# GNN stack on eight cores: the GCN bias as a rank-24 product, tanh read from PSUM with a scale, and new order lists

## The diff under test

The bias leaves VectorE. Since tanh(dinv * y + b) = tanh(dinv * (y + b / dinv)), the term b * (deg * dinv) is added in PSUM, by one product per graph with 24 contraction rows ahead of the fp32 ones of `agg`: 3 rows for each of 8 graphs, which hold deg * dinv split into high and low parts, masked to the graph at hand, against rows of the split bias. `agg_b` goes away; `tanh` reads PSUM with dinv as its scale, one instruction per graph in place of one per group, and writes V. New on VectorE are `degree_roots` and `bias_rows`, and a masked copy of 24 x 1024 at the end of `wa_cols`; new on TensorE is one transpose at the end of `wa_product`. The bias load shrinks from 128 to 24 partitions. All four order lists are new; TensorE gets a tenth warm-up product.

```diff
 PE_ORDER
-    warm:0 warm:1 warm:2 warm:3 warm:4 S_product:0 warm:5 warm:6 warm:7 D_rows:0 S_product:1 px:0 D_rows:1 warm:8
-    ha:0 px:1 hb:0 g_sum ha:1 ya:0 yb:0 S_product:2 b_sum hb:1 D_rows:2 S_product:3 ss:0 px:2 D_rows:3 qk_product
-    ha:2 wa_product hb:2 px:3 ya:1 py:0 ha:3 yb:1 ss:1 hb:3 ya:2 py:1 x1T:0 yb:2 ss:2 ya:3 x1T:1 wh:0 py:2 yb:3 ss:3
-    wh1_rows:0 wh:1 x1T:2 py:3 wh1_rows:1 hp:0 wh:2 x1T:3 wh1_rows:2 hp:1 wh:3 nx:0 wh1_rows:3 hp:2 agg:0 nx:1 hp:3
-    agg:1 nx:2 agg:2 nx:3 z:0 x3T:0 agg:3 u:0 x3T:1 z:1 x3T:2 wrows:0 z:2 u:1 u:2 wrows:1 p_sum:0 v:0 p_sum:1
-    wrows:2 x3T:3 z:3 v:1 u:3 p_sum:2 v:2 wrows:3 v:3 p_sum:3
+    warm:0 warm:1 warm:2 warm:3 warm:4 warm:5 S_product:0 warm:6 warm:7 S_product:1 D_rows:0 px:0 warm:8 D_rows:1
+    warm:9 ha:0 px:1 hb:0 ha:1 g_sum hb:1 ya:0 S_product:2 yb:0 b_sum ss:0 D_rows:2 S_product:3 px:2 qk_product ha:2
+    hb:2 D_rows:3 ya:1 px:3 yb:1 ss:1 wa_product py:0 ya:2 yb:2 py:1 ha:3 x1T:0 hb:3 ss:2 wh:0 ya:3 py:2 x1T:1
+    wh1_rows:0 yb:3 ss:3 wh:1 x1T:2 wh1_rows:1 py:3 hp:0 wh:2 wh1_rows:2 x1T:3 hp:1 wh:3 nx:0 wh1_rows:3 hp:2 agg:0
+    nx:1 hp:3 agg:1 nx:2 z:0 x3T:0 agg:2 nx:3 u:0 agg:3 x3T:1 z:1 x3T:2 wrows:0 z:2 u:1 u:2 wrows:1 p_sum:0 v:0
+    p_sum:1 wrows:2 x3T:3 z:3 v:1 u:3 p_sum:2 v:2 wrows:3 v:3 p_sum:3
 DVE_ORDER (first part)
-    const mask_of:0 HT_of:0 B_inv:0 HTB_dve:0 weights_of:0 HT_of:1 B_inv:1 HTB_dve:1 D_inv:0 D_inv:1 px_scaled
-    PT_first PT_of:1 W1_low g_parts px_low:1 HT_of:2 weights_of:1 B_inv:2 W2_center b_parts b2_halved HT_of:3
+    const HT_of:0 weights_of:0 B_inv:0 HTB_dve:0 HT_of:1 B_inv:1 HTB_dve:1 D_inv:0 D_inv:1 px_scaled PT_of:1
+    PT_first W1_low px_low:1 g_parts weights_of:1 HT_of:2 HT_of:3 B_inv:2 W2_center B_inv:3 b_parts D_inv:2
+    r_high_a:1 PT_of:2 D_inv:3 px_low:2 degrees r_low_a:1 b2_halved r_high_b:1 bias_rows PT_of:3 h_var:0 r_high_a:2
+    degree_roots r_low_a:2 y_of:0 h_var:1 px_low:3 r_high_b:2 y_of:1 v0:0 wa_cols norm0:0 v0:1 r_high_a:3 r_low_a:3
...
+            def wa_product():           # behind the old products
+                pe.wait_ge(s_roots, 3)
+                nc.tensor.transpose(ps[0:3 * NGRAPH, SPARE, ROOTS:ROOTS + N],
+                                    root_parts[:].rearrange("p j c -> p (j c)").bitcast(fp32), ident[:]).then_inc(s_wamm, 1)
...
             def agg(g):
+                pe.wait_ge(l_gcn, 16)
+                pe.wait_ge(s_bias, 5)
                 pe.wait_ge(s_fthi[2], done(g))
-                pe.wait_ge(l_gcn, 16)
-                for q in range(G):
-                    plain_product(graph_rows(g, q), lambda k: FTP[:, g, k, q, :],
-                                  lambda k: raw_gcn[:, k, :]).then_inc(s_agg, 1)
+                for q in range(G):
+                    mm(graph_rows(g, q), root_rows(g * G + q), bias_parts, start=True, stop=False)
+                for q in range(G):
+                    for k in range(KD):
+                        last = mm(graph_rows(g, q), FTP[:, g, k, q, :], raw_gcn[:, k, :], start=False, stop=k == KD - 1)
+                    last.then_inc(s_agg, 1)
...
+                T.tensor_tensor(roots, ps[0:3 * NGRAPH, SPARE, ROOTS:ROOTS + N].unsqueeze(1).to_broadcast([3 * NGRAPH, NGRAPH, N]),
+                                own_rows[:].unsqueeze(2).to_broadcast([3 * NGRAPH, NGRAPH, N]), ALU.mult).then_inc(s_wa, 1)
+            def degree_roots():         # root = deg * dinv, split: two 128x16 or smaller operations more
...
+            def bias_rows():            # two sums over the identity, three operations of 24x256
...
-            def agg_b(g):
-                dve.wait_ge(l_gcnb, 16)
-                dve.wait_ge(s_dinv, 1)
-                for q in range(G):
-                    dve.wait_ge(s_agg, each(g, q))
-                    T.scalar_tensor_tensor(V[:, g, q, :], graph_rows(g, q), dinv[:, g, q:q + 1], gcnb_row[:],
-                                           ALU.mult, ALU.add).then_inc(s_aggb, 1)
...
             def tanh(g):
-                act.wait_ge(s_aggb, done(g, G))
-                A(V[:, g, :, :], V[:, g, :, :], ACT.Tanh).then_inc(s_th, G)
+                for q in range(G):
+                    act.wait_ge(s_agg, each(g, q))
+                    A(V[:, g, q, :], graph_rows(g, q), ACT.Tanh, scale=dinv[:, g, q:q + 1]).then_inc(s_th, 1)
```

More of the change, by code:

```diff
@@ L14 @@
+    nx:1 hp:3 agg:1 nx:2 z:0 x3T:0 agg:2 nx:3 u:0 agg:3 x3T:1 z:1 x3T:2 wrows:0 z:2 u:1 u:2 wrows:1 p_sum:0 v:0
+    p_sum:1 wrows:2 x3T:3 z:3 v:1 u:3 p_sum:2 v:2 wrows:3 v:3 p_sum:3
 """
 DVE_ORDER = """
-    const mask_of:0 HT_of:0 B_inv:0 HTB_dve:0 weights_of:0 HT_of:1 B_inv:1 HTB_dve:1 D_inv:0 D_inv:1 px_scaled
-    PT_first PT_of:1 W1_low g_parts px_low:1 HT_of:2 weights_of:1 B_inv:2 W2_center b_parts b2_halved HT_of:3
-    B_inv:3 D_inv:2 PT_of:2 D_inv:3 degrees px_low:2 r_high_a:1 h_var:0 PT_of:3 r_high_b:1 wa_cols y_of:0 r_low_a:1
@@ new lines @@
+    PT_first W1_low px_low:1 g_parts weights_of:1 HT_of:2 HT_of:3 B_inv:2 W2_center B_inv:3 b_parts D_inv:2
+    r_high_a:1 PT_of:2 D_inv:3 px_low:2 degrees r_low_a:1 b2_halved r_high_b:1 bias_rows PT_of:3 h_var:0 r_high_a:2
+    degree_roots r_low_a:2 y_of:0 h_var:1 px_low:3 r_high_b:2 y_of:1 v0:0 wa_cols norm0:0 v0:1 r_high_a:3 r_low_a:3
+    h_var:2 r_high_b:3 mask_of:0 norm0:1 y_of:2 v0:2 e_mask:0 mask_of:1 h_var:3 e_rec:0 smask_cols norm0:2 y_of:3
+    v0:3 e_mask:1 v1_pos:0 norm0:3 e_rec:1 v1:0 e_mask:2 norm1:0 v1_pos:1 e_rec:2 v1:1 e_mask:3 v1_pos:2 norm1:1
@@ L24 @@
+    e_rec:3 v1:2 v2_stat:0 norm1:2 v1_pos:3 norm2:0 v1:3 norm1:3 x3_low:0 v2_stat:1 v2_stat:2 norm2:1 norm2:2 uz:0
+    x3_low:1 v2_stat:3 x3_low:2 w_max:0 uz:1 norm2:3 w_max:1 uz:2 p_of:0 v3:0 x3_low:3 w_max:2 p_of:1 norm3:0 v3:1
     uz:3 p_of:2 norm3:1 w_max:3 v3:2 p_of:3 v3:3 norm3:2 norm3:3
@@ L26 @@
 ACT_ORDER = """
[L27 to L31, removed]
@@ L32 @@
-    score_of:3 h_exp:2 e_exp:3 norm1:1 wh_scaled:3 nx_copy:1 h_exp:3 norm1:2 tanh:0 nx_copy:2 tanh:1 norm1:3 norm2:0
-    nx_copy:3 tanh:2 x3_high:0 z_of:0 norm2:1 norm2:2 x3_high:1 tanh:3 z_of:1 x3_high:2 e_col:0 z_of:2 e_col:1
-    norm2:3 adjTm_of:3 x3_high:3 z_of:3 e_col:2 norm3:0 norm3:1 e_col:3 norm3:2
+    table S_of:0 S_of:1 D_row_copy W1_high r_a:0 px_high:1 r_b:0 r_sq:0 r_b:1 r_a:1 W2_high r_sq:1 S_of:2 beta_row
+    S_of:3 px_high:2 uv_raw adjTm_of:0 r_a:2 h_mean2:0 r_b:2 px_high:3 r_sq:2 h_mean2:1 norm0:0 adjTm_of:1 r_a:3
@@ new lines @@
+    x1_copy:0 UV_high r_b:3 h_mean2:2 wh_cols:0 r_sq:3 norm0:1 ATd_of:0 adjTm_of:2 x1_copy:1 score_of:0 e_exp:0
+    h_mean2:3 norm0:2 wh_scaled:0 wh_cols:1 ATd_of:1 x1_copy:2 ATd_of:2 ATd_of:3 score_of:1 h_exp:0 e_exp:1
+    wh_cols:2 norm0:3 wh_scaled:1 x1_copy:3 score_of:2 h_exp:1 e_exp:2 norm1:0 wh_cols:3 wh_scaled:2 nx_copy:0
+    score_of:3 h_exp:2 e_exp:3 norm1:1 tanh:0 wh_scaled:3 nx_copy:1 h_exp:3 norm1:2 tanh:1 norm2:0 nx_copy:2
+    x3_high:0 z_of:0 norm1:3 tanh:2 nx_copy:3 norm2:1 tanh:3 norm2:2 x3_high:1 z_of:1 x3_high:2 z_of:2 adjTm_of:3
@@ L35 @@
+    e_col:0 e_col:1 norm2:3 x3_high:3 z_of:3 norm3:0 e_col:2 norm3:1 e_col:3 norm3:2
 """
 POOL_ORDER = """
-    identity AT_of:0 HTB_of:2 sq_sum:0 HTB_of:3 W2_low xb_of:0 h_rstd:0 sq_sum:1 deg_rsqrt xb_of:1 r_low_b:1
-    sq_sum:2 scale0:0 h_rstd:1 r_low_b:2 AT_of:1 xb_of:2 scale0:1 r_low_b:3 h_rstd:2 sq_sum:3 xb_of:3 scale0:2
-    h_rstd:3 UV_low scale0:3 scale1:0 scale1:1 scale1:2 v2:0 scale1:3 scale2:0 v2:1 v2:2 scale2:1 scale2:2 v2:3
+    identity HTB_of:2 sq_sum:0 HTB_of:3 sq_sum:1 W2_low deg_rsqrt xb_of:0 r_low_b:1 AT_of:0 h_rstd:0 xb_of:1
@@ L40 @@
+    h_rstd:1 r_low_b:2 xb_of:2 scale0:0 sq_sum:2 scale0:1 xb_of:3 h_rstd:2 r_low_b:3 sq_sum:3 scale0:2 h_rstd:3
+    AT_of:1 UV_low scale0:3 scale1:0 scale1:1 v2:0 scale1:2 scale2:0 scale1:3 v2:1 v2:2 scale2:1 scale2:2 v2:3
     scale2:3 scale3:0 scale3:1 scale3:2 scale3:3
@@ L115, in gnn_stack_kernel @@
         b2_half = sb("b2_half", [N, D])
-        gcnb_row = sb("gcnb_row", [N, D])
+        gcnb_row = sb("gcnb_row", [3 * NGRAPH, D])
+        own_rows = sb("own_rows", [3 * NGRAPH, NGRAPH])
+        low_row = sb("low_row", [3 * NGRAPH, 1])
+        root = sb("root", [N, NGRAPH])
+        root_parts = sb("root_parts", [N, NGRAPH, 3], f32r)
         a_sb = sb("a_sb", [N, KD, 2])
@@ L210, in w_rows_of, with root_rows @@
             return rows_of(g, 1)[:, :, 0:N]
+        ROOTS = WA + 2 * KD
+        idle = [R[s][0:3 * NGRAPH, 0, :, :, :].rearrange("p k q n -> p (k q n)") for s in range(2)]
+        roots = idle[0].rearrange("p (j n) -> p j n", n=N)
+        bias_hi, bias_parts = idle[1][:, 0:D], idle[1][:, D:2 * D]
+        def root_rows(j):
+            return roots[:, j, :]
         def hidden_rows(g, m):
@@ L228, in gnn_stack_kernel @@
         s_stored = sem("s_stored")
-        s_ones, s_zero, s_ident, s_const = sem("s_ones"), sem("s_zero"), sem("s_ident"), sem("s_const")
+        s_ones, s_ident, s_const = sem("s_ones"), sem("s_ident"), sem("s_const")
         s_w1hi, s_w1lo = sem("s_w1hi"), sem("s_w1lo")
@@ L269, in gnn_stack_kernel @@
```

(46 more changed lines are left out.)

## What the kernel has to compute

```python
x = layernorm(x + hypergraph(x, adj, W1, b1, gamma, beta, W2, b2))   # hidden width 512
x = layernorm(x + gat(x, adj, W, a))
x = layernorm(x + gcn(x, adj, W, b))
x = layernorm(x + attention(x, adj, nodemask, Wqk, Wv))

def gcn(inputs, adj, W, b):
    A = maximum(adj != 0, eye)
    deg = A.sum(-1)
    dinv = rsqrt(deg)
    norm = dinv[:, :, None] * A * dinv[:, None, :]
    return tanh(norm @ (inputs @ W) + b)
```

## Baseline

| | |
|---|---|
| median of 3 runs | 106.31 us (105.86 to 106.86) |
| the profiled execution's own time | 105.67 us |
| its span on the slowest core (4) | 103.2 us (the others 99.7 to 101.6) |
| TensorE | 90.8 us busy (88%), 582 matmuls |
| VectorE | 75.1 us (73%), 274 instructions |
| ScalarE | 56.5 us (55%), 142 |
| GpSimd | 55.9 us (54%), 104 |
| chain that ended last | GpSimd 33%, VectorE 19%, TensorE 12%, DMA 11%, ScalarE 10%, issue 7% |

### Its profile

How to read it: one execution, slowest core, us unless ns; L and a number is a source line. 1 busy time by engine, 2 the same in 40 slices (tenths; PEclk the granted TensorE clock), 3 DMA queues, 4 the chain that set the end, 5 groups by cost and what they waited for, 6 DMA issues and landing times.

```text
span 103.2 us, 1896 instructions; the slowest of 8 cores (99.7 to 103.2 us)
## 1 busy us (share of the span) xinstructions
PE 90.8 (88%) x582; PEld 81.2 (79%) x582; DVE 75.1 (73%) x274; ACT 56.5 (55%) x142; POOL 55.9 (54%) x104
## 2 busy tenths in 40 slices
PE   5998982999999999899999999998899999999200
PEld 4788861989999999799896869887789889999200
DVE  1584709992477667972666979899689888999970
ACT  5016156008986761844939999995574763643020
POOL 2020000725959999999999622434979254134450
PEclk9999999999999999999999999999999999999965
DMA  2889998983000000000000000000000000004214
GB/s 79 122 211 111 238 267 141 190 287 100 0 0 0 0 0 10 0 0 0 0 10 0 0 0 0 3 0 0 0 0 0 6 0 0 0 6 102 102 61 142
DMA packets 5017, 5.64 MB, mean 55 GB/s; under 512 B 1168, under 2 KB 3728, under 8 KB 5008
## 3 DMA queue, kind: packets, MB, share of 16 engines
q1 hardware_dynamic: 5008, 5.52, 22.7%
HBM read 4.47 MB, written 1.05 MB: 54 GB/s over the span
## 4 chain that ended last, share of the span: by engine, by line
POOL 33%; DVE 19%; PE 12%; DMA 11%; ACT 10%; issue 7%; SPq 3%; POOLq 1%; DVEq 0%; ACTq 0%
DMA raw_w<-in_w_t 11%; POOL rstd L1080 6%; DVE bn L725 4%; POOL r_lo L1023 4%; POOL VY L1055 4%; POOL xb L1050 4%; PE ps L473 3%; PE ps L346 3%; POOL VY L1100 2%; DVE VY L841 2%; DVE X L744 2%; POOL vare L1076 2%; POOL dinv L1044 2%; ACT VY L973 2%; PE ps L389 2%
## 5 line engine op out<-in xcount | busy, mean ns | idle before, releaser
L987 ACT ACTIVATE X<-VY,nmr,rstd 128x256 f32<-128x256 f32 x15 | 9.0, 602 | 10.9 <-POOL nmr L1083 10.9
L1076 POOL TENSOR_TENSOR vare<-mv,eps 128x2 f32<-128x2 f32 x15 | 3.6, 237 | 16.6 <-DVE mv L729 16.6
L725 DVE BATCH_NORM_STATS2 bn<-VY 128x6 f32<-128x256 f32 x32 | 12.0, 414 | 0.4 <-POOL VY L1100 0.4
L1080 POOL TENSOR_TENSOR rstd<-vare,neg_half 128x2 f32<-128x2 f32 x15 | 10.5, 701 | 0.0
L922 ACT ACTIVATE r<-ps,b_sb 128x256 f32<-128x256 f32 x16 | 6.7, 473 | 6.7 <-PE ps L352 3.4
L744 DVE TENSOR_SCALAR X<-VY,mv,rstd 128x256 f32<-128x256 f32 x17 | 6.9, 407 | 3.7 <-POOL rstd L1080 3.0
L346 PE MATMUL ps<-wuv_hi,FT_hi 128*128 128x256 f32 x32 | 9.6, 299 | 0.0
L346 PE MATMUL ps<-wuv_hi,FT_lo 128*128 128x256 f32 x32 | 9.0, 281 | 0.0
L346 PE MATMUL ps<-wuv_lo,FT_hi 128*128 128x256 f32 x32 | 9.0, 281 | 0.0
L1032 POOL TENSOR_TENSOR HTB<-HT,Binv 128x256 f32<-128x256 f32 x2 | 1.2, 614 | 14.2 <-DVE Binv L659 14.2
L882 ACT ACTIVATE S<-ps 128x256 f32<-128x256 f32 x4 | 1.5, 384 | 12.8 <-PE ps L405 12.8
(11 more groups left out here) (144 smaller groups left out, 292.9 us busy)
## 6 DMA issues: line engine op xcount, KB each, us to landing
raw_w<-in_w_t SPq DMA_DIRECT2D x2, 512.0 KB, 9.3
out_x<-X SPq DMA_DIRECT2D x3, 256.0 KB, 2.6
adj_run<-in_adj_t SPq DMA_DIRECT2D x2, 256.0 KB, 7.3
X<-in_x SPq DMA_DIRECT2D x2, 256.0 KB, 7.8
X<-in_x SPq DMA_DIRECT2D x1, 512.0 KB, 9.9
raw_qk_t<-in_wqk_t SPq DMA_DIRECT2D x1, 512.0 KB, 8.7
raw_gat_t<-in_gat_w_t SPq DMA_DIRECT2D x1, 256.0 KB, 8.4
raw_gat<-in_gat_w SPq DMA_DIRECT2D x1, 256.0 KB, 8.9
```

The lines of the kernel that those rows point to most:

```text
L725: T.bn_stats(bn6[:, layer, g, q, :], V[:, g, q, :]).then_inc(s_bn[layer], 1)
L987: A(X[:, g, q, :], V[:, g, q, :], ACT.Identity, scale=rstd[:, layer, g, q:q + 1], bias=nmr[:, layer, g, q:q + 1]).then_inc(s_xna[layer], 1)
L1076: P.tensor_tensor(vare[:, layer, g, :], mv[:, layer, g, :, 1], eps[:], ALU.add).then_inc(s_vare[layer], 1)
L1080: P.tensor_tensor(rstd[:, layer, g, :], vare[:, layer, g, :], neg_half[:, 0:G], ALU.pow).then_inc(s_rstd[layer], 1)
```

## Measured

The kernel now needs 1.1% more time.

The changed kernel took 107.13 us (106.37 to 114.55 in 20 runs) against 106.03 us (105.15 to 106.99 in 20 runs): the ratio is 1.0113, with a 95% interval of 1.0085 to 1.0141. Forecast were 105.3 us. Timed again later on two chips, the same kernel came to ratios of 1.0032 (1.0002 to 1.0062) and 1.0048 (1.0010 to 1.0086). So it is 1.1% slower in the first runs and 0.3 to 0.5% in the later ones. The later intervals leave out 1 only narrowly, and on one of the two chips the plain medians even lie the other way (105.48 us against 105.59 for the kernel before): what is sure there is that nothing was gained.

What follows compares the result with a forecast made beforehand. TensorE's nearly full instruction stream was taken as the bound around and behind the GCN. Added products +1.0 us and regained idle time -2.0 us summed to -1.0 us: 105.3 us, range 103.7 to 107.0.

Steps and rivals of the forecast that it cites:

- debit: TensorE, mostly where it is full: eight added products, neighbours starting 0.12 us apart, cost about 1.0 us.
- first credit: TensorE, 10 to 20 us: new lists give it work during the W2 sums, against 2.35 us idle; 1.0 us regained.
- second credit: GCN and tail: idle such as 0.69 us ahead of one `agg` closed, group 3's `agg` sooner; 1.0 us regained.
- price for tanh: ScalarE in the GCN: eight tanh of about 398 ns replace four of 624 ns, 2.5 to 3.2 us in all.
- 2.5 us put back on VectorE: VectorE, earlier than the crowded stretch: one 24 x 1024 operation from PSUM, three of 24 x 256 and small ones.
- way to the other side: TensorE behind 20 us: no idle time, later `wa_product` holds others, products paid in full; 107.5 us; slower over 1%: 0.20.

## Afterwards

### Why the prediction was wrong

The forecast was 105.3 us, a gain of 1.0 us; measured was a loss of 1.1%, and 107.13 us lies above the range of 103.7 to 107.0. The sum had one debit of 1.0 us for TensorE and two credits of 1.0 us each. Two steps of it failed by their size: the debit measured 1.5 to 1.6 us, and the clock, which fell in the first runs, stood in the sum at nothing. The credits hardly came where they were counted. What the rest of the change gives, read from the kernel without the added products, is 1.2 us on one chip and 2.05 us on another; that this is near the 2.0 us of the sum is luck in part.

**Main cause of the loss: eight small products on an engine with no idle time.** Taking the bias products out of the changed kernel, and nothing else, brought it from 105.62 to 104.05 us on one chip, and from 0.3% slower than before to 1.2% faster (without them it was 1.9% faster on another chip). TensorE's work from the first GCN product to the last product of the kernel took 30.3 us in the kernel before, 31.2 us in the changed one and 29.8 us in the changed one without them, on every core. They eat up all that the rest of the change gives. They are the largest term of the 1.1% too: 1.6 us against the 0.7 us or so that goes with the clock (below); without them, by these numbers, an estimate, the kernel would have gained about 0.5 us even in the first runs.

**The debit was mis-sized.** The prediction said that neighbouring split products start 0.12 us apart, so that eight cost 1.0 us. The trace shows 0.43 us for each pair (63.39 to 63.82 us), 1.7 us for four pairs; 1.5 us of it arrives in TensorE's stretch, since without the products the engine waits 0.33 us for ScalarE, and with them it does not. The 0.12 us was read in the middle of a run of twelve products of one kind; a pair between fp32 products does not get it. Having only 24 rows does not help either: their weight load takes 182 ns in the median, that of 128 rows 190. The Trainium skill, "TensorE: Matmul & The Clock Gate", section "LDWEIGHTS (loading the stationary operand)", says that the load depends on the columns and not on the contraction rows; this trace agrees. Why a pair costs 0.43 and not 0.24 us was not isolated.

**The first credit was mostly not there.** The prediction counted 1.0 us regained between 10 and 20 us from 2.35 us of idle time. That idle time was read on the slowest core, where TensorE waited 2.3 us for sums over weights, for whose transfer VectorE had waited 3.19 us; core 0 was busy for 10.00 of those 10 us. Putting only TensorE's new head (and `px_low:1` before the weight sums) into the old kernel gave 105.50 against 105.77 us, a ratio of 0.9996 (0.9952 to 1.0040), so 0.5 us at most. It brought the slowest core nearer to the median (0.70 us behind it instead of 1.30), but the median core was no faster. In the changed kernel at the full clock the first GCN product starts no earlier than in the kernel before (63.39 against 63.41 us on core 3).

**The second credit was half right.** The prediction counted 1.0 us in the GCN and the tail. The wait of 0.69 us ahead of one GCN product was indeed closed, and without the added products TensorE's stretch from there to its end is 0.5 us shorter than in the kernel before (29.8 against 30.3 us). Also, VectorE lost 3.9 us of work between 66 and 84 us (15.63 to 11.72 us busy). But VectorE did not bound that stretch: TensorE was busy for 17.30 of 18 us before and 17.87 after, and VectorE's time became idle time, 2.9 us of it waiting for GpSimd's addition behind tanh. Beyond the 0.69 us there was hardly anything on TensorE to regain. The prediction said itself that this engine is full; its sum should have treated the engine's own added time as the only term that counts in full. Its price for tanh was low as well (476 ns a graph, not 398), and so was its estimate of 2.5 us put back on VectorE (1.4 us to split the bias, 1.0 us for the roots and 1.2 us for the masked copy on core 4); neither reached TensorE, whose only wait between 24 and 96 us is one of 0.3 us.

**The prediction's own way to the other side came half true.** It named 107.5 us, with the added products paid in full on an engine without idle time and with a step that was moved back in its list (`wa_product`) and new waits holding up others. The first half happened. The second did not: the 0.3 us are all the waiting there is. That 107.13 us lies near 107.5 is therefore in part luck, as the rest came with the clock.

**The clock was not in the prediction.** In the first runs the cores' mean granted clock was about 0.960; in the later runs of the same kernel on two chips it was 0.979. The first profile shows 0.81 from about 15 to 31 us on four cores and to 22 or 23 us on two; products that start 0.12 us apart at the full clock start 0.13 us apart there. From the start of the second weights' products to the first GCN product a core took 44.3 us at the full clock, 45.2 us on a core with the short dip and 46.0 us with the long one. That is 0.9 us on the cores with the short dip and 1.7 us on those with the long one, which end last. It fits the times: 107.13 us in the first runs against 105.62 and 105.48 us later. But the kernel before was slower in the first runs too, 106.03 us against 105.29 and 105.59, so that of these 1.5 us or so only about 0.7 show in the ratio, the difference between 1.1% and 0.3 to 0.5%. This share of the loss is argued from traces; no run puts the dip in or takes it out. The Trainium skill, "TensorE: Matmul & The Clock Gate", section "Seeing it yourself", tells of a current limit that takes a whole die to 13/16, 0.81, when three or more of its cores run dense products, and holds it while the load lasts. The level agrees with this trace. But six cores had it and two of one die did not, it ended while the load went on, and the same program did not show it in its later runs on two chips. Whether the dip is that limit is not shown.

What stays open: what brings the dip, and whether the old kernel had it in some of the runs beside the first ones (its only trace from then shows 1.00, but its median was the highest there). Leaving out two of the ten warm-up products came to 105.67 us on a chip without the dip, which decides nothing. Open too is how the gain of 1.2 to 1.9% that shows without the products divides between the lists and the work taken from VectorE. In TensorE's stretch 0.5 us of it are seen, and the slowest core ends 0.4 to 0.6 us behind the median one instead of 1.2 to 1.3; what is left was not traced. Two runs on it say nothing: the old head of TensorE's list beside VectorE's new list took 114.63 us, with one wait of 4.57 us, and the old bias in the new lists took 112.69 us, with TensorE busy for 3.72 and 3.44 of 6 us in two stages.

### What to carry to other kernels

Work moved from an engine with slack to the full one costs nearly its whole price, and work taken from the one with slack gives only the waits that it caused: here 1.5 us of TensorE's time against 0.5 us from a closed wait. Price a small product by how far it moves its neighbour of another kind, not by the spacing within a run of equals. And read idle time on several cores before counting it: a wait on the slowest core may be a transfer that came late only there.

### What the runs showed of the hardware

- A core's granted clock can drop to 0.81 for 7 to 15 us in the middle of dense work and come back while the work goes on; neighbours of the same die may keep 1.00. It was there in the first trace of the changed kernel and on none of the eight cores in its two later traces.
- In an idle stretch of TensorE of 4.57 us the granted clock fell to 0.50, and it was 0.50 for about 7 us in all; the kernel with it was 8% slower than before.
- Tanh over 128x256 from PSUM with a scale per row took 476 ns, an exponential of the same size without one 400 ns. Two such tanh took 0.95 us where one over 128x512 from SBUF had taken 0.62.
